# First stage: window attention on quarters and halves of the TensorE array, two neighbouring windows per lane group

### Which function is being tuned?

```python
x = x + _L0_conv_ref(_gn(x), ...)    # window attention
x = x + _L1_conv_ref(_gn(x), ...)    # 3x3 convolution, then 64x64 mixing
x = x + _L2_conv_ref(_gn(x), ...)    # focal modulation
x = x + _L3_conv_ref(_gn(x), ...)    # nearest code of 512

# First stage: window attention on quarters and halves of the TensorE array, two neighbouring windows per lane group
qkv = xw @ qkv_w + qkv_b
attn = jnp.einsum('whqd,whkd->whqk', q, k) * hd ** (-0.5)
attn = jax.nn.softmax(attn + rel_bias[None], axis=-1)
out = jnp.einsum('whqk,whkd->whqd', attn, v)
out = out.transpose(0, 2, 1, 3).reshape(-1, N, C) @ proj_w + proj_b
```

### Which lines change?

- Scores: images now go to the two row halves of the array, even and odd windows of a neighbouring pair to the two column halves, in 64 x 49 pieces. A lane of `prob` is now a token of the even window (lanes 0 to 48) or the odd one (64 to 112); it has 113 lanes. The block-diagonal q is gone. Twice as many score matmuls, each with the same 196 columns.
- q and k: four matmuls on 64 x 64 quarters in place of two on the whole array. They are made three rows ahead, with two buffers for q and k and four for the window tokens.
- Values: image by image on row halves, 16 matmuls of 64 columns in place of 8 of 128.
- Turning: 32 transposes of 49 x 98 on row halves, into two banks, in place of 16 of 98 x 98. ScalarE still takes four pieces of 392 columns.
- Weighing is done in the same row rather than in the next one, into a bank that the scores of image 0 also use. The projection goes to the turn bank of the even windows; its bias is added through `att_bias`, made once at the start (wproj times the value bias, plus the projection bias).
- VectorE writes the normalized tokens once, and GpSimd copies them (`twice`). The order of the pieces of VectorE, ScalarE and TensorE in a row is new, with places B and C for the interleaved work.

Left out below: constants (LN = 64 + 49), set-up, the first and last row, semaphores' start values, and longer runs of removed lines, which stand in the listing above. The indentation is cut by eight.

```diff
-    xw = [sb(f"xw{i}", [128, WPR, 2, TOK], ctx=ph) for i in (0, 1)]
-    q_diag = sb("q_diag", [128, WPR, 2 * TOK], ctx=ph)
-    k_heads = sb("k_heads", [128, WPR, NH, TOK], ctx=ph)
+    xw = [sb(f"xw{i}", [128, WPR, 2, TOK], ctx=ph) for i in range(4)]
+    q_t = [sb(f"q_t{i}", [128, WPR, TOK], ctx=ph) for i in (0, 1)]
+    k_heads = [sb(f"k_heads{i}", [128, WPR, NH, TOK], ctx=ph) for i in (0, 1)]
     v_heads = [sb(f"v_heads{i}", [2 * TOK, WPR, 128], ctx=ph) for i in (0, 1)]
...
+    prob = [sb(f"prob{i}", [LN, NWP, 2, SC], ctx=ph) for i in (0, 1)]
+    prob_t = sb("prob_t", [2 * TOK, NWP, 2, NH, TOK], ctx=ph)
+    top = [sb(f"top{i}", [LN, WPR * NH], ctx=ph) for i in (0, 1)]
+    total = [sb(f"total{i}", [LN, WPR * NH], ctx=ph) for i in (0, 1)]
+    inv = [sb(f"inv{i}", [LN, WPR * NH], ctx=ph) for i in (0, 1)]
...
-    CONV_AT = {(1, "B"): (0, 0, 6), (2, "A"): (0, 6, 9), (2, "B"): (1, 0, 3), (3, "B"): (1, 3, 9),
-               (4, "B"): (2, 0, 6), (5, "A"): (2, 6, 9), (5, "B"): (3, 0, 3), (6, "B"): (3, 3, 9)}
-    CTX_AT = {(7, "B"): 0, (0, "A"): 1, (0, "B"): 2, (1, "A"): 3}
+    CONV_AT = {(1, "C"): (0, 0, 4), (2, "B"): (0, 4, 9), (2, "C"): (1, 0, 3), (3, "B"): (1, 3, 5), (3, "C"): (1, 5, 7),
+               (4, "B"): (1, 7, 9), (4, "C"): (2, 0, 4), (5, "B"): (2, 4, 9), (5, "C"): (3, 0, 4), (6, "B"): (3, 4, 9)}
+    CTX_AT = {(7, "C"): 0, (0, "B"): 1, (0, "C"): 2, (1, "B"): 3}
...
-    qkv_bank, score_bank, tail_bank, turn_bank, head_bank = bank[0:2], bank[2:4], (bank[4], bank[6]), bank[5], bank[7]
+    qkv_bank, score_bank, tail_bank, turn_bank = bank[0:2], bank[2:4], (bank[4], bank[6]), (bank[5], bank[7])
+    head_bank, proj_bank = bank[2], bank[5]
...
+        def rescale(R, b, h, by, ready, done, op):
+            rows = prob[b][:, 2 * h:2 * h + 2, :, :].rearrange("p i e (g k) -> p (i e g) k", g=NH)
+            pool.wait_ge(ready, 2 * R + h + 1)
+            pool.tensor_tensor(rows, rows, by[b][:, HSC * h:HSC * h + HSC].unsqueeze(2)
+                               .broadcast_to([LN, HSC, TOK]), op).then_inc(done, 1)
+        def less(R, b, h):
+            rescale(R, b, h, top, top_ready, less_top, ALU.subtract)
+        def scaled(R, b, h):
+            rescale(R, b, h, inv, inv_ready, prob_ready, ALU.mult)
+        def twice(R, i):
+            pool.wait_ge(xw_ready, R + 1)
+            need(pool, v_done, R - 3)
+            pool.sem_inc(passed, 1)
+            pool.tensor_copy(xw[i % 4][:, :, 1, :], xw[i % 4][:, :, 0, :]).then_inc(twice_ready, 1)
         def pair(t, second, first, third):
+            last = isinstance(t, int) and t == LAST
             for r in range(WPR):
+                R, b = row_of(t, r), r % 2
                 n = {1: second, 5: first}.get(r)
                 if n is not None:
                     norm(n)
...
+                if not (last and r >= WPR - 2):
+                    twice(R + 2, r + 2)
+                if not (last and r == WPR - 1):
+                    less(R + 1, 1 - b, 0)
+                    less(R + 1, 1 - b, 1)
+                if r == WPR - 1 and third is not None:
+                    norm(third)
+                if not (last and r == WPR - 1):
+                    scaled(R + 1, 1 - b, 0)
+                    scaled(R + 1, 1 - b, 1)
...
+        def qk(R, i):
+            act.wait_ge(qk_done, R + 1)
+            need(act, s_done, 2 * (R - 1))
+            for image in (0, 1):
+                p_out, p_in = (slice(C * m, C * m + C) for m in (image, 1 - image))
+                act.activation(q_t[i % 2][p_out, :, :], qkv_bank[0][p_in, 0:ROWPOS].rearrange("p (w n) -> p w n", n=TOK),
+                               ACT.Identity, bias=q_bias[p_in, :], scale=float(HD) ** -0.5)
             for h in range(NH):
-                ins = act.activation(k_heads[:, :, h, :],
+                ins = act.activation(k_heads[i % 2][:, :, h, :],
                                      qkv_bank[1][:, 0:ROWPOS].rearrange("p (w n) -> p w n", n=TOK), ACT.Identity,
                                      bias=k_bias[:, h:h + 1], scale=head_mask[:, h:h + 1])
             ins.then_inc(qk_ready, 1)
         def exps(R, b, h):
             act.wait_ge(less_top, 2 * R + h + 1)
-            part = prob[b][:, HWIN * h:HWIN * h + HWIN, :]
+            part = prob[b][:, 2 * h:2 * h + 2, :, :]
             act.activation(part, part, ACT.Exp).then_inc(exp_ready, 1)
-        def turned(R, g):
-            act.wait_ge(t_done, 4 * R + g + 1)
-            act.activation(prob_t[:, 2 * g:2 * g + 2, :, :].rearrange("p w e n -> p (w e n)"),
-                           turn_bank[0:2 * TOK, 0:2 * SC], ACT.Copy).then_inc(t_taken, 1)
+        def turned(R, h):
+            act.wait_ge(t_done, 2 * R + h + 1)
+            for odd in (0, 1):
+                act.activation(prob_t[:, 2 * h:2 * h + 2, odd, :, :],
+                               turn_bank[odd][0:2 * TOK, 0:2 * SC].rearrange("p (i n q) -> p i n q", i=2, q=TOK),
+                               ACT.Copy).then_inc(t_taken, 1)
+        def values(R, b):
+            act.wait_ge(v_done, R + 1)
+            act.sem_inc(passed, 1)
+            for image in (0, 1):
+                dst = v_heads[b][:, :, C * image:C * image + C].rearrange("p w (g e d) -> p w g e d", e=2, d=HD)
+                src = qkv_bank[image][0:2 * TOK, :].rearrange("p (w g e d) -> p w g e d", w=WPR, e=2, d=HD)
+                for e in (0, 1):
+                    ins = act.activation(dst[:, :, :, e, :], src[:, :, :, e, :], ACT.Identity,
+                                         scale=v_mask[:, HD * e:HD * e + 1])
+            ins.then_inc(v_taken, 1)
...
         def heads_out(R):
             act.wait_ge(o_done, R + 1)
+            need(act, proj_done, R)
             act.activation(att[:].rearrange("p (i w j) -> p w i j", i=WS, j=WS),
-                           bank[7][:, 0:ROWPOS].rearrange("p (w i j) -> p w i j", i=WS, j=WS), ACT.Identity,
-                           bias=vec[:, BV:BV + 1]).then_inc(o_taken, 1)
-
...
             for r in range(WPR):
                 R, b = row_of(t, r), r % 2
-                front, ahead = not (last and r == WPR - 1), not (last and r >= WPR - 2)
-                if not (isinstance(R, int) and R == 0):
-                    heads_out(R - 1)
+                front, ahead = not (last and r == WPR - 1), not (last and r >= WPR - 3)
                 turned(R, 0)
                 if front:
                     values(R + 1, 1 - b)
+                    exps(R + 1, 1 - b, 0)
                 turned(R, 1)
                 if front:
-                    exps(R + 1, 1 - b, 0)
+                    exps(R + 1, 1 - b, 1)
+                heads_out(R)
                 if ahead:
...
+                    qk(R + 3, r + 3)
...
-        def qk(R, b):
+        def qk(R, i):
             pe.wait_ge(xw_ready, R + 1)
...
+            if isinstance(R, int) and R == 1:
+                pe.wait_ge(qk_ready, 1)
+            need(pe, v_taken, R - 1)
+            pe.sem_inc(passed, 1)
+            for image in (0, 1):
+                p, other = (slice(C * m, C * m + C) for m in (image, 1 - image))
+                pe.matmul(qkv_bank[0][other, 0:ROWPOS], wq[p, p], xw[i % 4][p, :, 0, :], start=True, stop=True)
+                ins = pe.matmul(qkv_bank[1][p, 0:ROWPOS], wk[p, p], xw[i % 4][p, :, 0, :], start=True, stop=True)
+            ins.then_inc(qk_done, 1)
+        def scores(R, i, h):
+            if h == 0:
+                pe.wait_ge(qk_ready, R + 1)
+                need(pe, s_taken, 4 * R)
+                need(pe, o_taken, R - 1)
+            else:
+                pe.wait_ge(s_taken, 4 * R + 2)
+            pe.sem_inc(passed, 1)
+            for k in (0, 1):
+                for image in (0, 1):
+                    for odd in (0, 1):
+                        p, w = slice(C * image, C * image + C), 2 * (2 * h + k) + odd
+                        ins = pe.matmul(score_bank[image][C * odd:C * odd + TOK, SC * k:SC * k + SC],
+                                        q_t[i % 2][p, w, :], k_heads[i % 2][p, w, :, :].rearrange("p h k -> p (h k)"),
+                                        start=True, stop=True)
+            ins.then_inc(s_done, 1)
+        def values(R, i):
+            pe.wait_ge(qk_ready, min(R + 2, ROWS) if isinstance(R, int) else R + 2)
+            pe.wait_ge(twice_ready, R + 1)
+            pe.sem_inc(passed, 1)
+            for w in range(WPR):
+                for image in (0, 1):
+                    p = slice(C * image, C * image + C)
+                    ins = pe.matmul(qkv_bank[image][0:2 * TOK, C * w:C * w + C],
+                                    xw[i % 4][p, w, :, :].rearrange("p e n -> p (e n)"), wv[p, p], start=True, stop=True)
+            ins.then_inc(v_done, 1)
+        def turn(R, b, h):
+            pe.wait_ge(prob_ready, 2 * R + h + 1)
+            need(pe, t_taken, 4 * R + 2 * h)
+            if h == 1:
+                pe.wait_ge(row_done, R + 1)
+            pe.sem_inc(passed, 1)
+            for k in (0, 1):
```

(150 more changed lines are left out.)

117 lines of the change are left out of this document (21 added, 96 removed).

### Where does the old version spend its time?

One profiled execution on the slowest core, in us unless ns is written; L12 is line 12 of the kernel. 1 busy time (PEld: TensorE's weight loads), 2 busy tenths in 40 slices (PEclk: granted clock), 3 DMA queues, 4 the chain that ended last, 5 costly groups with the idle time before them and its releaser, 6 DMA issues. The chain is left out here.

```text
span 4694.5 us, 92049 instructions
## 1 busy us (share of the span) xinstructions
PE 3965.6 (84%) x30967; PEld 2545.8 (54%) x30967; DVE 3721.0 (79%) x7370; ACT 2168.0 (46%) x4132; POOL 2039.2 (43%) x1392
## 2 busy tenths in 40 slices
PE   3788889888888888984999999977888888888875
PEld 2666666666666666663777777743333333333431
DVE  4687787787777787873888888847888888988986
ACT  2655555555555555540444444433444344344431
POOL 2433343333333333430000000005888888888887
PEclk9899999999999999986999999988999899989986
DMA  2003322233333323323454545523333433443332
GB/s 57 15 30 67 60 59 52 63 71 71 71 71 71 71 60 65 66 50 80 128 139 133 140 134 137 139 60 68 73 60 60 86 73 59 75 70 73 59 59 44
DMA packets 623246, 354.73 MB, mean 76 GB/s; under 512 B 555008, under 2 KB 583680, under 8 KB 616576
## 3 DMA queue, kind: packets, MB, share of 16 engines
q1 hardware_dynamic: 509952, 323.92, 27.9%
q0 software_dynamic: 112896, 25.74, 6.3%
HBM read 241.46 MB, written 151.46 MB: 84 GB/s over the span
## 5 line engine op out<-in xcount | busy, mean ns | idle before, releaser
L1684 POOL DMA_INDIRECT y_out<-codes_d,code x768 | 1197.0, 1559 | 268.0 <-issue 182.7
L1118 PE MATMUL psum<-lev_hi,mats 112*112 112x448 f32 x2560 | 792.0, 392 | 33.6 <-DVE lev_lo L1233 29.1
L517 POOL TENSOR_TENSOR prob<-prob,top 98x784 f32<-98x784 f32 x256 | 385.2, 1505 | 754.2 <-DVE top L819 754.0
L1499 PE MATMUL psum<-codes,x_s 64*128 64x512 f32 x1536 | 500.4, 732 | 216.6 <-DVE code L1783 211.0
L524 POOL TENSOR_TENSOR prob<-prob,inv 98x784 f32<-98x784 f32 x256 | 384.5, 1502 | 473.9 <-DVE inv L830 473.9
L1783 DVE FIND_INDEX8 code<-best,psum 128x8 uint32<-128x512 f32 x784 | 534.4, 690 | 0.0
L1118 PEld LDWEIGHTS psum<-lev_hi,mats 112*112 112x112 f32 x2560 | 451.8, 179 | 148.3 <-issue 34.5
L1776 DVE MAX8 best<-psum 128x8 f32<-128x512 f32 x784 | 504.8, 684 | 21.0 <-PE psum L1502 19.3
L1118 PE MATMUL psum<-lev_lo,mats 112*112 112x448 f32 x1280 | 498.5, 389 | 0.0
L573 ACT ACTIVATE prob_t<-psum 98x392 f32<-98x392 f32 x512 | 258.5, 505 | 496.0 <-PE psum L667 495.9
L645 PE MATMUL psum<-k_heads,q_diag 128*98 128x196 f32 x2048 | 444.3, 354 | 44.2 <-issue 36.8
(11 more groups left out here) (179 smaller groups left out, 7373.7 us busy)
## 6 DMA issues: line engine op xcount, KB each, us to landing
bands_d<-parts_d SPq DMA_DIRECT2D x56, 756.0 KB, 11.7
mats<-bands_d SPq DMA_DIRECT2D x128, 245.0 KB
ctx_d<-ctx_t SPq DMA_DIRECT2D x16, 1792.0 KB, 11.2
x_in<-in_x SPq DMA_DIRECT2D x16, 1568.0 KB, 6.7
resid_d<-x SPq DMA_DIRECT2D x16, 1568.0 KB, 5.9
gated_d<-acc SPq DMA_DIRECT2D x64, 392.0 KB, 2.9
x_in<-resid_d SPq DMA_DIRECT2D x16, 1568.0 KB, 6.9
g_in<-gated_d SPq DMA_DIRECT2D x16, 1568.0 KB, 15.3
```

The source lines that it names most:

```text
L517: pool.tensor_tensor(rows[h], rows[h], top[b][:, cols[h]].unsqueeze(2).broadcast_to([2 * TOK, HSC, TOK]), ALU.subtract).then_inc(less_top, 1)
L1118: ins = pe.matmul(bank[NB * l + h][0:RPW, 0:IH * RP], mats[l][b][:, part, o, :], x, start=(o == 0 and n == 0), stop=(o == NMAT[l] - 1 and ...
L1499: pe.matmul(banks[m], x_s[g % 2][p, k, :], codes[p, :], start=True, stop=False)
L1684: pool.indirect_dma_start(dst, None, codes_d, bass.IndirectOffsetOnAxis(ap=code[j % RING][m][:, 0:1], axis=0), compute_op=ALU.add).then_in ...
```

### What were the times without the change?

| | us |
|---|---|
| time, median of 3 runs (4694.79 to 4695.74) | 4694.84 |
| the profiled execution's own time | 4696.24 |
| its span in the profile | 4694.5 |

### Did it help?

The kernel now needs 1.9% more time.

The changed kernel takes 4783.79 us (median of 4 runs, 4778.01 to 4796.18) against 4695.29 us (4694.79 to 4696.71): ratio 1.0192, 95% interval 1.0171 to 1.0212. It is slower. The profiled execution has a span of 4794.2 us and a mean granted clock of 0.836, before 4694.5 us and 0.921. The profile is of the slowest of the four executions (4796.18 us).

The account below looks back on a forecast made before the run. TensorE with its waits bounds the first stage before, VectorE with some waits after (12.2 us busy a row). A row takes 14.0 us instead of 15.9: 1.9 x 128 = 243 us less, 4450 us, range 4360 to 4590.

Parts of the forecast that it names:

- What bounds the stage: First stage, 128 window rows: TensorE with its program order's waits bounds it before, VectorE with some waits left after.
- TensorE's saving: First stage, each row: scores 1.5 us, q and k 0.8, values and turning 0.6 saved; about 2.9 us together.
- VectorE's saving of 0.62 us: First stage, each row: VectorE writes tokens once, so 0.62 us less, 12.2 us a row.
- GpSimd's small copy: First stage: GpSimd gains a copy of some 0.5 us and stays far from its limit.
- TensorE's granted clock, 0.94: First stage: the granted clock of the kernel before, 0.94, was left as it is.
- The row of 14.0 us: First stage: a row takes 14.0 us instead of 15.9, bound by VectorE with some waits left.
- The way to the other side: First stage: shared-bank loop doesn't fit the row, narrow weight loads don't overlap; 16.5 us a row, 4770 us; slower 0.10.

### Why was the prediction wrong?

The forecast was 4450 us (4360 to 4590), faster; measured were 4783.79 us, slower.

- What bounds the stage. It said TensorE with the waits of its program order before the change, and VectorE after it. The second didn't come: VectorE was busy for 11.7 of 16.55 us a row, and TensorE, half of the time at half speed, stayed the one waited for.
- TensorE's saving, put at 2.9 us a row from the length of quarter and half records in the kernel before. This held. At the high clock scores fell from 2.98 to 1.74 us (forecast 1.45), turning from 2.0 to 1.2, values from 1.99 to 1.60 (forecast 1.7 each), q and k from 1.3 to 0.8 (forecast 1.5 and 0.7). Busy time weighted by the clock fell from 13.0 to 10.3 us a row.
- VectorE's saving of 0.62 us and GpSimd's small copy. The size held: VectorE fell from 12.4 to 11.7 us a row, and the copy takes 0.54 us.
- TensorE's granted clock, 0.94, was left as it was. This is the step that failed. The stage's clock went from 0.94 to 0.74; TensorE ran at 1.2 GHz for about half of it. The change left new waits in about half of the rows, 51.2 us on VectorE's bias and 48.6 us on GpSimd's scaling in 1000 us, which did not stand in the old list. After such a wait the values took 2.93 in place of 1.60 us, and VectorE then waited for TensorE. Over 127 rows, TensorE's 341 us less work were met by 346 us lost to the low clock, and 102 us more idle time made the loss of 107 us.
- The row of 14.0 us. It failed with the clock, 16.55 us were measured. With a filler of 2.24 us in the wait and a clock of 0.96 a row took 15.1 us, so it may not have held at the high clock either; the row at the turn of the loop still took 23.05 us, where VectorE has 14.8 us of work in order and TensorE waits up to 5.5 us on no releaser that the profile shows.
- The way to the other side. It gave 16.5 us a row and 4770 us, near the measured 16.55 and 4783.79, by a loop through the bank that scores and heads share, and by narrow weight loads that don't overlap. The nearness is chance. The 32 narrow records of the values took 1.60 us with their loads busy for 1.46 of these, so they do overlap, and the wait that the emptying of the heads can explain was 0.69 us in the rows looked at.

The main cause, as the runs show it: TensorE's granted clock fell from 0.94 to 0.74 in the stage, and the time lost to it, 346 us more, ate all of the saved work. That the clock is the lever is shown: three useless matmuls of the whole array (2.24 us a row) put into the wait for the scaled probabilities made the changed kernel 165 us faster, 4618.55 us, with the clock at 0.96; the same three in TensorE's busy stretch made it 278 us slower, 5061.72 us. Useless narrow transposes in the wait gave 4668.00 us and 0.86. Moving VectorE's sums ahead of a step that waits for the convolution gave 4672.81 us without any work added. All three that act on the wait are faster than the kernel before, by 1.6, 0.6 and 0.4%.

Why the clock fell has two parts. The table gives the time lost to the low clock in a pair of images (8 rows), worked out from the traces as TensorE's busy time times the missing share of the clock, mean of pairs 4 to 16. Rows are window rows, counted in a pair by ScalarE's emptying of the heads. In the changed kernels the context products stand in rows 0 and 1, the convolution in rows 2 to 6. The turn of the loop lies in row 0 of the changed kernels and in row 7 of the kernel before.

| us a pair | rows 0 and 1 | rows 2 to 7 |
|---|---|---|
| kernel before | 1.0 | 3.9 |
| changed kernel | 15.3 | 11.3 |
| wide filler in the wait | 4.0 | 0.6 |
| narrow filler in the wait | 9.5 | 2.4 |
| wide filler in the busy stretch | 10.7 | 12.6 |
| VectorE's sums earlier | 14.5 | 6.5 |
| q, k, values on the whole array | 9.7 | 3.9 |

In the kernel before, the 3.9 us lie in row 7, its turn of the loop. In rows 2 to 7 the new waits are a cause by themselves: the filler removes the loss in the wait and leaves it in the busy stretch, and the earlier sums, with no work added, take 4.8 of the 11.3 us. In rows 0 and 1, which hold more than half of the loss, the waits are not enough to explain it: the clock falls at the long waits at the turn of the loop in both kernels, but in the changed one it stays low while TensorE works nearly without a break. The earlier sums hardly help there, and added work helps even in the busy stretch.

The kind or the amount of TensorE's work is thus a second cause. Two runs speak for it too, in all rows: the narrow filler was 49 us behind the wide one, though it was also shorter (1.77 us against 2.24), and putting q, k and values back on the whole array gave 4680.53 us at a clock of 0.86, with more work and the same idle time, 357 us. It shows where the clock came back, too (450 us to the end of the stage, from the clock records of the traces): in the changed kernel in 35 of 52 cases during the convolution and never during scores or values; with the wide filler in the wait in 13 of 16 cases, and in the busy stretch in 62 of 75, during the filler. Whether width or amount counts stays open.

The Trainium skill ("TensorE: Matmul & The Clock Gate", section "A second HAM failure mode: psum-queue depth-cycling") tells of a kernel whose TensorE idles briefly between groups of matmuls so often that its clock swings between the two levels and throughput suffers. This case's trace agrees for rows 2 to 7: the clock stood at 1.00 up to waits of 0.90 and 3.08 us and at 0.50 behind them. It doesn't explain rows 0 and 1. The same page (section "Part 4: PE-mode transpose") says that transposes don't count as busy in the same way; here a filler of float32 transposes alone raised the clock from 0.74 to 0.86. The measurement decides: in this kernel they held the clock in part, less than the whole-array filler did, which was longer.

### What carries over to other kernels?

Work taken from TensorE isn't all gain, since its clock can fall with it: price its pieces at both levels of the clock, and look for the wait that the saving will open. Check by putting useless matmuls into that wait, and the same into a busy stretch. If the kernel gets faster with the first and not with the second, the wait costs the clock, and the order of the engine that TensorE waits for is the first thing to mend. Then read the lost time row by row, as one mean clock can hide two causes. Busy time doesn't show any of this: it was 13.7 us a row in both kernels, though the work at the high clock fell by 2.7 us.

### What did the runs show of the hardware?

The clock didn't come back by a nearly unbroken run of records alone. In the changed kernel TensorE was busy for nearly all of 734 to 764 us, at 0.50 throughout, with narrow pieces, the q and k products, the projection and the context products. The clock rose when the convolution began. The columns are the stretch, its length, busy us (x instructions) of PE, PEld, DVE, ACT and POOL, then PEclk, DMA share and GB/s:

```profile
734.00:740.00 6.00, 6.00 (x58) 4.15 (x56) 3.49 (x8) 2.02 (x6) 1.67 (x1) 0.50 0.01 3
740.00:746.00 6.00, 6.00 (x89) 4.43 (x92) 5.41 (x8) 2.81 (x6) 1.70 (x1) 0.50 0.57 194
746.00:752.00 6.00, 5.93 (x100) 4.73 (x92) 5.67 (x17) 4.11 (x8) 2.23 (x2) 0.50 0.19 78
752.00:758.00 6.00, 5.65 (x50) 4.03 (x50) 4.32 (x9) 1.96 (x6) 3.44 (x4) 0.50 0.01 3
758.00:764.00 6.00, 6.00 (x89) 4.39 (x92) 5.32 (x9) 2.85 (x6) 1.50 (x1) 0.50 0.01 3
764.00:770.00 6.00, 5.26 (x115) 3.15 (x108) 3.79 (x8) 4.92 (x9) 3.76 (x3) 0.91 0.95 206
```

Those two rows, 0 and 1, took 25.15 and 18.11 us in the mean, with the wide filler 23.05 and 15.78 us at clocks of 0.78 and 0.96. The kernel before runs the same context products in its rows 0 and 1 at 0.95 and 0.98, between values, scores and turning on nearly the whole array. So a kernel can be held at the low level by what it runs there, not only by its gaps. What brings it back can be read behind the turn of the loop. With the wide filler TensorE waited there too, and the clock rose during the filler, with no wait of turning filled by it:

```profile
1046.38 1.56 PE L676 MATMUL psum<-k_heads,q_t 64*49 64x196 f32 x16 [4.58 <-issue]
1047.87 2.98 PE L699 MATMUL psum<-codes,ident 128*128 128x392 f32 x6
1050.78 0.59 PE L710 MATMUL psum<-ident,prob 49*98 49x49 f32 x16
1051.30 0.88 PE L676 MATMUL psum<-k_heads,q_t 64*49 64x196 f32 x16
```

Which property of the records decides is open: with q, k and values alone put back on the whole array, the two rows had 0.65 and 0.72.
